# Group norm centred by TensorE, and waits, sends and reads put in another order, in a four-stage RWKV and attention kernel

**Profile.** One profiled execution on the slowest core, in us unless ns is written; L12 is line 12 of the kernel. 1 busy time (PEld: TensorE's weight loads), 2 busy tenths in 40 slices (PEclk: granted clock), 3 DMA queues, 4 the chain that ended last, 5 costly groups with the idle time before them and its releaser, 6 DMA issues.

```text
span 723.9 us, 9358 instructions
## 1 busy us (share of the span) xinstructions
PE 616.4 (85%) x3680; PEld 382.5 (53%) x3680; DVE 465.4 (64%) x583; ACT 290.4 (40%) x428; POOL 222.3 (31%) x249
## 2 busy tenths in 40 slices
PE   4798897789969899898899996988977789878887
PEld 2344445456835556554567763444455467555554
DVE  3526969986656676766144548078699776546664
ACT  2322041133627665556545432311411426456442
POOL 2242864421223222211124418037544211222000
PEclk9899998979979999999899999899999899999999
DMA  8600000000686556530000040000000004666610
GB/s 332 268 1 0 1 0 1 1 0 5 165 225 144 134 132 134 133 68 2 1 1 1 11 176 3 0 1 0 1 0 1 1 4 131 123 152 155 153 36 29
DMA packets 15986, 49.37 MB, mean 68 GB/s; under 512 B 2572, under 2 KB 7310, under 8 KB 13360
## 3 DMA queue, kind: packets, MB, share of 16 engines
q1 hardware_dynamic: 15944, 48.79, 25.2%
HBM read 31.61 MB, written 16.99 MB: 67 GB/s over the span
## 4 chain that ended last, share of the span: by engine, by line
PE 57%; DVE 28%; DMA 6%; ACT 4%; issue 3%; SPq 2%; POOL 0%; DVEq 0%; ACTq 0%
PE PS L730 7%; PE PS L585 6%; PE PS L586 5%; DMA stacks<-mask_rows 5%; DVE mx L1389 4%; PE PS L929 4%; DVE PS L1191 4%; PE PS L885 4%; PE PS L943 3%; PE PS L647 3%; PE PS L843 3%; PE PS L910 3%; PE PS L853 2%; DVE xm L1161 2%; DVE sx L1206 2%
## 5 line engine op out<-in xcount | busy, mean ns | idle before, releaser
L1389 DVE TENSOR_REDUCE mx<-PS 128x2 f32<-128x1024 f32 (+1 forms) x96 | 117.3, 1222 | 65.4 <-PE PS L885 37.8
L1697 ACT ACTIVATE probs<-PS 128x1024 f32<-128x1024 f32 x96 | 98.4, 1025 | 85.0 <-PE PS L910 84.2
L929 PE MATMUL PS<-probs,vp 128*32 128x256 f32 x768 | 52.9, 395 | 0.0
L704 PE MATMUL PS<-vhi,sel 128*128 128x512 f32 x64 | 38.6, 603 | 16.6 <-DVE xc L1206 4.9
L1906 POOL CAST mxs<-mx 128x8 fp32r<-128x8 f32 x32 | 6.2, 192 | 151.0 <-DVE mx L1389 150.9
L1191 DVE TENSOR_TENSOR PS<-PS,kS 128x512 f32<-128x512 f32 x64 | 43.6, 687 | 9.4 <-PE PS L707 9.2
L1835 POOL TENSOR_TENSOR xm<-xm,xaP 128x1024 f32<-128x1024 f32 x20 | 44.7, 2248 | 14.5 <-DVE xm L1161 14.4
L885 PE MATMUL PS<-stacks 49*128 49x512 f32 x128 | 33.2, 514 | 15.1 <-DVE mx L1389 14.6
L910 PE MATMUL PS<-stacks 51*128 51x256 f32 x384 | 41.1, 293 | 5.0 <-ACT probs L1697 4.5
L1843 POOL TENSOR_TENSOR sq<-sq,rr 128x512 f32<-128x512 f32 x16 | 20.4, 1278 | 81.1 <-DVE sq L1206 81.1
L585 PE MATMUL PS<-xm,wr 128*128 128x512 f32 x72 | 37.9, 607 | 5.3 <-DVE xm L1161 4.4
(11 more groups left out here) (207 smaller groups left out, 1380.3 us busy)
## 6 DMA issues: line engine op xcount, KB each, us to landing
stacks<-planes SPq DMA_DIRECT2D x16, 576.0 KB
planes<-split SPq DMA_DIRECT2D x8, 768.0 KB, 3.8
stacks<-planes SPq DMA_DIRECT2D x16, 384.0 KB
planes<-split SPq DMA_DIRECT2D x8, 512.0 KB, 3.2
wa<-in_wa SPq DMA_DIRECT2D x1, 3328.0 KB, 21.3
wr<-in_w SPq DMA_DIRECT2D x3, 1024.0 KB, 6.1
planes<-split SPq DMA_DIRECT2D x24, 128.0 KB, 3.2
planes<-split SPq DMA_DIRECT2D x8, 256.0 KB, 3.9
```

Source lines behind the costliest of these rows:

```text
L704: mm(PS[:, bank, :], R("spread", j), vhi[:, n], start=True, stop=False)
L929: last = mm(PS[32 * h:32 * h + 32, 4, (G % 2) * SEQ:(G % 2 + 1) * SEQ], vp[:, place, block + kt, head * VW:head * VW + 32], probs[:, G % 2 ...
L1389: v.tensor_reduce(out, got, AX_X, ALU.max).then_inc(s.max_ready, 1)
L1697: a(probs[:, G % 2, kk, t].rearrange("p e i q -> p e (i q)"), PS[:, 0:2, :], ACT.Exp)\
```

**Old kernel.**

| What | Value |
|---|---|
| three timed runs | 728.11, 725.11, 727.19 us; median 727.19 |
| profiled execution | 725.96 us, span 723.9 us, granted TensorE clock 0.95 |
| busy: PE, DVE, ACT, POOL | 616.4, 465.4, 290.4, 222.3 us |
| chain that ended last: PE, DVE, DMA, ACT | 57%, 28%, 6%, 4% of the span |
| DMA | 49.37 MB, mean 68 GB/s |
| matmuls of L885 and L910 (queries, keys of the attentions) | 33.2 and 41.1 us |
| maxima, L1389 (DVE) | 117.3 us |

**Reference program.**

```python
# RWKV layer, 32 heads of 8 channels; out comes from a recurrence over the tokens
og = out.reshape(b, l, h, s_)
m = og.mean(-1, keepdims=True)
va = ((og - m) ** 2).mean(-1, keepdims=True)
og = ((og - m) / jnp.sqrt(va + 1e-05)).reshape(b, l, e) * gn_w + gn_b      # the group norm
x1 = x + og * g @ Wo.T
...   # layer norm, token shift, x1 + sigmoid(xr2 @ Wfr.T) * (square(relu(xk2 @ Wfk.T)) @ Wfv.T)
# attention, 16 heads of 16: softmax(q k^T + mask) v, times an output matrix, added to x
```

**Change tried.** The constant matrix of the group norm's mean becomes one minus the mean, so that TensorE's product is the centred value; ScalarE squares it from PSUM and, in a new stage, writes it to SBUF scaled by `gn_w`. VectorE's subtraction goes, and its two multiplications by weight and deviation become one of both chunks. The spread of the deviations moves to the next bank, since the centred values stay in the first.

Beside that: in the second attention the units are sent and read at other steps, and in both the mask rows are issued ahead of the planes; the sums of the second attention sit at another place of a step and their inverses between the two maxima; in the second layer TensorE has one more stage of projections ahead of `maa1(ly, 1)`; GpSimd's mask conversion comes after its additions for the first half; the first piece of the second layer's weights is loaded earlier, and one ScalarE copy of the MLP comes after an exponential.

```diff
+SENDS, READS, LATE_SENDS = {0: 2, 4: 4, 8: 6}, {1: 2, 2: 3, 5: 4, 6: 5, 9: 6, 10: 7}, {1: 3, 5: 5, 9: 7}
...
-DVE_FINISH = (0, 1, 4, 4, 5, 7, 7, 7, 8, 10, 11, 11, 11, 12, 13, 15)
+DVE_FINISH = (4, 4, 5, 7, 7, 7, 8, 10, 11, 11, 11, 12, 13, 15)
...
-            tail = {15: [("sum", 2)], 16: [("den", 2, 0), ("den", 2, 1)], 17: [("o", 2, 0, 0), ("o", 2, 0, 1)],
-                    18: [("o", 2, 1, 0), ("o", 2, 1, 1)]}
+                early = {16: [("sum", 2)], 17: [("den", 2, 0), ("den", 2, 1)], 18: [("o", 2, 0, 0), ("o", 2, 0, 1)]}
+                return [("sum", old)] if inside and g == 0 and old >= 0 else early.get(k, [])
+            tail = {18: [("o", 2, 1, 0), ("o", 2, 1, 1)]}
...
-                for e in range(2):
-                    out = stack_rows(at)[64 * e:64 * e + TERM_ROWS, slot:slot + UNIT_STEPS]
...
                 sp.dma_start(out[:, :, 0:SEQ].bitcast(F32),
                              mask_floats[TERM_ROWS:P:64, SEQ * (n // CH):SEQ * (n // CH + 1)].unsqueeze(1).to_broadcast([2, UNIT_STEPS * PAIRS, SEQ]))\
                   .then_inc(signal, 16)
+                for e in range(2):
+                    out = stack_rows(at)[64 * e:64 * e + TERM_ROWS, slot:slot + UNIT_STEPS]
...
+                if at == 0:
+                    wcut = [0, WOFF["r"], WOFF["o"], WCOLS]
+                    sp.wait_ge(s.w_ready, HALVES)
+                    sp.dma_start(wr[:, 0:wcut[1]], d["w1"][:, 0:wcut[1]]).then_inc(s.ld_w1, 16)
                 sp.wait_ge(s.y_ready, PLANES * (at + 1))
...
-                    if n < STACK_UNITS:
+                    if at == 0 and n < STACK_UNITS:
                         if k % UNIT_STEPS == 0:
                             send_terms(at, n)
                         else:
                             stack_terms(at, n)
+                    if at == 1:
+                        if k in SENDS:
+                            send_terms(at, SENDS[k])
+                        if k in READS:
+                            stack_terms(at, READS[k])
+                        if k in LATE_SENDS:
+                            send_terms(at, LATE_SENDS[k])
...
-                    last = mm(PS[:, B, c * SEQ:(c + 1) * SEQ], K("head_mean"), part(vv, b)[:, c], start=True, stop=True)
-                last.then_inc(s.gmean_ready, 1)
+                    last = mm(PS[:, B, c * SEQ:(c + 1) * SEQ], K("head_centre"), part(vv, b)[:, c], start=True, stop=True)
+                last.then_inc(s.gcentred, 1)
...
-                    last = mm(PS[:, B, c * SEQ:(c + 1) * SEQ], K("head_pick", c), apart(b), start=True, stop=True)
+                    last = mm(PS[:, B + 1, c * SEQ:(c + 1) * SEQ], K("head_pick", c), apart(b), start=True, stop=True)
...
-                    for stage in (norm1, project, norm1, project, project, norm1, project, project, project):
+                    for stage in (norm1, project, norm1, project, project, norm1, project, project, project, project):
                         next(stage)
                     maa1(ly, 1)
...
-                dve.wait_ge(s.gmean_ready, ft + 1)
-                v.tensor_tensor(part(vv, b), part(vv, b), by_chunk(B), ALU.subtract).then_inc(s.gcentred, 1)
-                yield
...
                 dve.wait_ge(s.grstd_spread, ft + 1)
+                dve.wait_ge(s.gscaled, CH * (ft + 1))
+                v.tensor_tensor(part(vv, b), part(vv, b), by_chunk(B + 1), ALU.mult).then_inc(s.gnormed, 1)
+                dve.wait_ge(s.gnormed, ft + 1)
                 for c in range(CH):
-                    y = part(vv, b)[:, c]
-                    v.scalar_tensor_tensor(y, y, vcol(ly, "gn_w", c), by_chunk(B)[:, c], ALU.mult, ALU.mult)\
-                        .then_inc(s.gnormed, 1)
...
                     if at == 1:
                         maximum(0)
+                        summed = [sb for sb in range(BATCH - 1) if has(at, k, "sum", sb)]
+                        for sb in summed:
+                            invert(sb, (0,))
                         maximum(1)
+                        for sb in summed:
+                            invert(sb, (1,))
+                            split_inverse(sb)
...
-                a(part(sq, b), part(vv, b), ACT.Square).then_inc(s.gsquared, 1)
+                a(part(sq, b), by_chunk(B), ACT.Square).then_inc(s.gsquared, 1)
...
+                yield
+                for c in range(CH):
+                    a(part(vv, b)[:, c], by_chunk(B)[:, c], ACT.Copy, scale=vcol(ly, "gn_w", c)).then_inc(s.gscaled, 1)
...
-                    if at == 0 and k == M1_STEP:
-                        mlp_high(0)
                     if at == 0:
                         exponential(0)
+                        if k == M1_STEP:
+                            mlp_high(0)
...
+                to_end(projections(ly, 0))
                 pool.wait_ge(s.ld_mask, 32 * (ly + 1))
                 gp.tensor_scalar(mask_floats, mask_view(ly), 0, -MASKED, ALU.is_equal, ALU.mult).then_inc(s.aug_ready, 1)
-                to_end(projections(ly, 0))
...
-    put(con, COFF, "head_mean", np.where(same_head, f32(1.0 / S), f32(0))[:, V_ORDER][V_ORDER])
+    put(con, COFF, "head_centre", (np.eye(P, dtype=f32) - np.where(same_head, f32(1.0 / S), f32(0)))[:, V_ORDER][V_ORDER])
```

More of the change, by code:

```diff
@@ L84 @@
 ASIZES = dict(q=CH * DIM, k=CH * DIM, v=CH * DIM, o=GROUPS * DIM, m1=CH * HID, m2=MT * DIM)
-CSIZES = dict(mean=P, eps=1, y_eps=1, token_pick=BLOCKS * P, head_mean=P, head_sum=P, reduce=2 * 32, ident=P,
+CSIZES = dict(mean=P, eps=1, y_eps=1, token_pick=BLOCKS * P, head_centre=P, head_sum=P, reduce=2 * 32, ident=P,
               head_pick=CH * P, any_pick=P, blocks=BLOCKS, head_var=CH * 32, sums=32, den_pick=P)
@@ L123 @@
           "two two two three three three begin")
-DVE_END = ("two three first two three two three two first three two three two two three two three two three three two three",
-           "two three first two three two three first two three two three two two three two three two three three two three "
+DVE_END = ("first two three two three two first three two three two two three two three two three three two three",
+           "first two three two three first two three two three two two three two three two three three two three "
            "begin")
-ACT_END = ("two three two three two begin two three begin three two begin three two two begin three three",
-           "two three two three two three two three begin two begin begin three two two begin three three")
-ACT_FIRST = 12
+ACT_END = ("two three two three two three two begin two three begin three two begin three two two begin three three",
+           "two three two three two three two three two three begin two begin begin three two two begin three three")
+ACT_FIRST = 14
 VCOLS = len(RWKV_VECS) * CH
@@ L234, in build @@
             ginverse_ready inverse_ready
-            gmean_ready gcentred gsquared gvar_ready gstd_ready grstd_ready grstd_spread gnormed zg_ready o_ready x1_ready
+            gcentred gsquared gvar_ready gstd_ready grstd_ready grstd_spread gscaled gnormed zg_ready o_ready x1_ready
             x2_ready fr_ready fk_ready rr_ready relu_ready kk_ready fv_ready fmul_ready x_out
@@ L340, in fill @@
             if i == 0:
-                return []
-            tail = {15: [("sum", 2)], 16: [("den", 2, 0), ("den", 2, 1)], 17: [("o", 2, 0, 0), ("o", 2, 0, 1)],
-                    18: [("o", 2, 1, 0), ("o", 2, 1, 1)]}
+                early = {16: [("sum", 2)], 17: [("den", 2, 0), ("den", 2, 1)], 18: [("o", 2, 0, 0), ("o", 2, 0, 1)]}
+                return [("sum", old)] if inside and g == 0 and old >= 0 else early.get(k, [])
+            tail = {18: [("o", 2, 1, 0), ("o", 2, 1, 1)]}
             last = [("dg", k - ATT_STEPS)] if 0 <= k - ATT_STEPS < GROUPS else []
@@ L346, in fill @@
                 return tail.get(k, []) + last
-            rows = {0: [(old >= 0, ("sum", old)), (more, ("q", b + 1, 0)), (more, ("k", b + 1, 0, 0))],
+            rows = {0: [(more, ("q", b + 1, 0)), (more, ("k", b + 1, 0, 0))],
                     1: [(old >= 0, ("den", old, 0)), (old >= 0, ("den", old, 1)), (more, ("q", b + 1, 1)),
@@ L457, in _ @@
             sp.dma_start(X[:, CH:], d["x"][:, CH:]).then_inc(s.ld_x1, 16)
-            ccut = COFF["head_mean"]
+            ccut = COFF["head_centre"]
             sp.dma_start(con[:, P:ccut], d["con"][:, P:ccut]).then_inc(s.ld_pick, 16)
@@ L507, in stack_terms @@
                 signal, _ = stacked_all(at, n)
-                for e in range(2):
-                    out = stack_rows(at)[64 * e:64 * e + TERM_ROWS, slot:slot + UNIT_STEPS]
-                    sp.dma_start(out.rearrange("p s t x -> p (s t x)").bitcast(F32),
-                                 planes[at][n, :, 64 * e:64 * e + 64].rearrange("a (d q) x -> d a (q x)", q=4))\
-                      .then_inc(signal, 16)
                 if n <= 1:
@@ L520, in stack_terms @@
                   .then_inc(signal, 16)
+                for e in range(2):
```

(15 more changed lines are left out.)

**Forecast.** It took TensorE's waits to bound the second attention and the second layer's start, and VectorE to pace the recurrence's second half. Terms 4.5 + 3.5 + 3 + 1 made 12 us of gain: 715 us, range 707 to 724.

**Outcome.** The edit cost 1.2% of the run time.

| Kernel | Median | Runs | Ratio to before, 95% interval |
|---|---|---|---|
| before | 727.19 us | 11 | |
| after | 734.63 us | 11 | 1.0119 (1.0079 to 1.0159) |

The change made the kernel about 8.7 us slower (1.19% of 727.19), where I had forecast 12 us faster. The ratio is formed from fast runs alone, without the slowest run after (744.8 us), so it isn't the quotient of the two medians, which are 7.4 us apart. The profiled execution after took 734.14 us, span 732.3 us, granted clock 0.943.

What follows compares the result with a forecast made beforehand.

Steps and rivals of the forecast that it cites:

- Second attention: TensorE's waits for the stack reads: three of six reads asked for one step earlier, half the waits go, 4 to 5 us.
- Mask rows ahead of the planes: Stack reads: the mask rows come first; mentioned beside the earlier reads, with no size of its own.
- Start of the second layer: TensorE's idle 5.2 us: additions and L1150 end perhaps 2 us sooner, r projection fills the wait; net 3.5 us.
- Group norm: VectorE in the recurrence's second half loses 0.7 us a batch, 3 us in all; last two batches 0.5 us a layer.
- The rest: Sums and inverses put elsewhere, earlier weight load and later copy: about zero to 1 us together, of either sign.
- The slower outcome that I named: Sends behind reads hold SyncE, shift rows some 4 us late three times, inverses cost 2 us: 14 us, 729 us; slower 0.03.

**Why the prediction was wrong.**

The main cause of the slower kernel is the new steps of sends and reads in the second attention: terms of q and k are sent to DRAM (a send) and read back into the stacks (a read, which brings the planes) at other steps than before. Put alone into the kernel before they took it from 727.3 to 739.9 us (ratio 1.0175), and with the old steps alone put back the kernel after took 723.5 us in place of 734.6. The second cause is that each read issues its mask rows ahead of its planes: with the planes first again the kernel after took 729.4 us. With both put back it took 715.8 us, ratio 0.9822: everything else in the change is worth 12.9 us by the ratio (11.4 by the medians), and the two cost 12.9 and 8.5 us. That 12.9 us is near the 12 us forecast is luck: 4.5 of the 12 were to come from the reads.

- Second attention, forecast 4 to 5 us less, since three of six reads are asked for a step earlier and TensorE's wait for them was 8.8 us. This step failed, in its sign. The wait for the planes only went from 8.8 to 7.9 us, and the key scores, which had waited 0.2 us for the rows of the maxima (small transfers of each step), now waited 9.2 us. With the new steps alone in the kernel before, the first wait went from 8.8 to 6.1 us and the second from 0.2 to 7.3 us. A read asked for a step earlier also left less than 2 us sooner there, as it had to wait for its send. A read, a send right behind it and the next read come within two steps; in the kernel after one send took 6.25 us, and the rows whose issue ended at 637.2 us, behind a read issued at 635.2, landed 5.31 us later. Rows issued with no read under way landed in 2.4 us, with one exception. Right behind a read they took 4.0 to 4.6 us before as well, but there TensorE was waiting for the read itself until 0.2 to 0.4 us before they landed. I had priced only the wait that a read ends, and not the small transfer on the next step's path that shares the DMA engines with it and that this wait had hidden. With only the three early reads put back the key scores waited 4.0 us and the kernel took 729.0 us; the rest of the cost, 5.9 us, is that of the late sends.
- The loss was more than the waits. TensorE's idle time over the same work grew by 4.9 us, and its busy time by 10.1 us, because the granted clock went from 0.96 to 0.84: after a stretch with TensorE busy 3.43 of 6 us it was 0.59. No term of my sum had this.
- Mask rows ahead of the planes: I named it and gave it no term. It cost 8.5 us. The wait for the fixed rows (constant rows of the stacks) stands just ahead of the mask rows' issue, so what was moved behind them took on that wait: the planes of the second unit left 6.6 us behind the fixed rows in place of 0.6. In the traces this is 3.0 to 4.9 us of attention 2; where the rest lies wasn't located. This could be read from the diff.
- Start of the second layer, forecast 3.5 us: the mechanism was right and the size low, 5.3 us (91.4 to 86.1). TensorE's wait for VectorE's two instructions was 5.2 us and is 0.7, since the r projection was put into it; the two instructions beside GpSimd's additions took 4.0 us in place of 5.1; the wait for the tanh came to 1.6 us, as forecast about 1.7. These idle times account for 2.9 us. The other 2.4 us the sum did not have: over the stage TensorE's busy time fell from 83.4 to 81.0 us, at a granted clock of 1.00 in place of 0.96. Behind the wait of 5.2 us a pair of the projection's matmuls had taken 2.07 us, and now takes 1.12. From the timeline after, 444 to 462 us:

```profile
445.43 3.99 DVE L1158 SCALAR_TENSOR_TENSOR xc<-sx,vec,xaP 128x512 f32<-128x512 f32 x2
...
449.47 1.12 PE L593 MATMUL PS<-xc,wr 128*128 128x512 f32 x2 [0.70 <-DVE xc L1158]
...
454.77 1.98 PE L678 MATMUL PS<-rst,wr 128*128 128x512 f32 x4 [1.60 <-ACT rst L1561]
```

- Group norm, forecast 3 us in the recurrences and 1 at the ends of the layers: mis-sized. The first product of the group norm to the o projection went from 20.98 to 19.79 us in each layer, 2.4 us together. Nothing came at the ends, where TensorE is busy: from that o projection to the first query score of the second attention it took 69.4 us both times. And in layer 1 the gain was gone again by the first maximum of the attention, 88.9 us behind the first product both times. ScalarE's copies cost nothing that shows.
- The rest, forecast zero to 1 us: the sums in their new place are worth 3.5 us by two pairs of traces, which the timed runs don't confirm or exclude. The earlier weight load and the later copy weren't tested alone. Of the 12.9 us that the change is worth without its two costs, about 6.5 are located, 5.3 at the start of the second layer and 1.2 in its group norm; where the rest lies is open.
- The slower outcome that I named, with 3%, had the send behind a read and late rows in it, and a size of 14 us, near the 12.9 measured. Its mechanism was wrong in the main, and that its size came near is luck: it had SyncE held up by its wait for the send, some 4 us for the rows three times, and 2 us for inverses between the maxima. The rows left at most 1.7 us behind ScalarE's copy. With the rows issued by ScalarE, 0.03 us after its copy, they still took 4.7 to 5.4 us, the key scores waited 11.5 us, and the kernel took 734.3 us. With the sums and inverses in their old place it was no faster, 738.5 us. And the slower outcome did not come from the steps alone: 3% was far too low for a path on which I had found six waits for DMA.

**What to carry to other kernels.**

Before a large transfer is moved earlier, look for the small ones that share the DMA engines and are needed within the next step; the gain is at most the wait that goes, and that wait may have hidden another that ends just behind it; to the loss belong every transfer that comes to stand behind the large one, and TensorE's lower clock after each new wait. When issues are put in another order on one queue, the waits between them move with them: check which transfer each wait was for. A change of many parts is best priced part by part, since here 12.9 us of gain were hidden under 21.4 us of cost.

**What the runs showed that I had not expected.**

- Rows of the maxima, 4 KB for an issue, needed 4.7 to 5.4 us to land from ScalarE's own queue while reads of 384 KB for an issue were under way; another queue bought nothing that shows (734.3 against 734.6 us; ratios 1.0081 and 1.0119, intervals that overlap).
- The clock is worth something in the other direction too: at the start of the second layer 2.4 of the 5.3 us gained were TensorE's busy time, at a granted clock of 1.00 in place of 0.96.
- Over the same work in attention 2 two thirds of the extra time, 10.1 of 15.0 us, were matmuls at a lower granted clock (0.84 against 0.96), and 4.9 us were waits.
- The two costs add: the steps cost 1.8% whether the mask rows or the planes come first (1.0119 against 0.9942, 1.0002 against 0.9822), and the mask order costs 1.2% with the new steps and with the old ones; together 3.0% (0.9822 to 1.0119).
